# Graph layer on one core: degree counts by DVE and small transfers, bias added by DVE, low digit in two 16-bit operations, another order at the end

## The chip, the cores and the metric

The kernel runs on 1 core of one Trainium2 chip. Its metric is device time in microseconds (us), the median of a few runs. The engines are PE (matrix products, with PEld for its weight loads), DVE (vector), ACT (scalar and activation), POOL and SP; SP only issues transfers here. Every engine runs its own instruction stream in program order and waits on semaphores, so an instruction that waits holds back all that stands behind it on that engine.

## The reference, cut to what matters

6250 nodes of 128 features, 200000 edges sorted by destination.

```python
h = jnp.maximum(_layernorm(x, axis=-1), 0.0)
msg = jnp.einsum('ed,fd->ef', h[src], W_msg)
agg = jax.ops.segment_sum(msg, dst, num_segments=N)
deg = jax.ops.segment_sum(jnp.ones_like(dst, dtype=x.dtype), dst, num_segments=N)
agg = agg / jnp.maximum(deg, 1.0)[:, None]
out = jax.nn.relu(jnp.einsum('nd,fd->nf', h, W_self) + b_self + agg)
mu = jnp.mean(out, axis=-1, keepdims=True)
var = jnp.mean(jnp.square(out - mu), axis=-1, keepdims=True)
return x + (out - mu) * jax.lax.rsqrt(var + LN_EPS) * gamma + beta
```

## The kernel before, in words

**Steps and groups.** The sorted edges are cut into 1600 chunks of 125, the destination nodes into 3125 windows of 2. A step is one chunk seen from one window; there are 4724 steps, in 40 groups of 120 (the last has 50 columns of steps). A group is 12 pairs of 10 steps for PE and ACT, and 6 one-hot batches of 20 steps for DVE, which keeps a ring of 4 batches.

**The loop of a group g.** POOL gathers the group's edge rows (L435). ACT makes `codes` (L478, L480), which says for every edge of a step which of the window's two nodes it belongs to (1 or 2). PE turns the three planes of edge data and the codes into `tabs` by matmuls with an identity (`turn`, L1025 to L1029, issued in group g-1 after pair 2); ACT copies them out of PSUM (L487). DVE then forms, in `digits`, the one-hots of the source node's high and low digit (`high_oh` L889, `low_oh` L891; a node's place in its tile of 128 is 16 times the high digit plus the low digit), and in `onehots`, per batch, the product of the two (`oh_pairs` L903, read as fp8 by PE) and the one-hot of tile and slot (`oh_cell` L906). PE multiplies these two into `counts` (L1042), ACT copies them to the `slab` (L612), and during group g+1 PE multiplies the slab by the node features, 98 `products` (L1052) spread over pairs 1 to 11. DVE joins the sums of a window over its steps (`join`, L869, of group g-2, behind batch 3), PE applies W_msg (`rows_of`, L1073), ACT divides by the degree (`scale_rows`, L545) and POOL scatters the rows to `agg_rows` in DRAM (L443).

**Degrees.** In `group` DVE makes `slot_oh` from the codes plane of tabs (L917), PE counts the edges of each step in two matmuls with 2 columns of weights (`count_degs`, L1061, behind pair 2's products), DVE scans them along the steps (`scan_deg`, L857, behind batch 2, waiting for L1061), PE transposes the result (`turn_degs`, L1066, behind pair 6), and DVE takes the maximum with 1 and the reciprocal (L878 after batch 5, L882 in the next group).

**Self part and bias.** In groups 3 to 15 PE turns and multiplies two batches of two node tiles per group (`turn_h` L1082, `self_of` L1092), each started by a matmul with 3 rows of weights that lays the bias into PSUM (L1090). The three bf16 parts of the bias are made by DVE in group 2 (`split_bias`, L778 to L786, behind batch 0).

**Output.** Ten output batches of 4 tiles are streamed: the batch j loads what group `OB_GROUP[j]` scattered, then `add_self` (L838) three groups later, statistics and shift four, `out_ln` on ACT (L535) and `scale_out` on DVE (L845, L847) five groups later. The last five batches follow after group 39, by DVE alone with a square root by ACT (`last_add`, `last_ln`). SP issues the loads (L399) and stores (L405) of the output batches, the x tiles at the start (L358), the zeros for `agg_rows` (L389) and the packed chunk rows (L381).

## Time and profile before

| | us |
|---|---|
| median of 3 runs (787.67 to 788.7) | 788.17 |
| the profiled execution's own time | 789.33 |
| its span, first to last instruction | 787.5 |
| PE busy in the span | 708.2 |
| DVE busy | 715.5 |
| ACT busy | 604.1 |

The span lies 1.83 us inside the profiled execution's own time, and that execution is 1.16 us above the median. PE and DVE are both busy for about nine tenths of the span, so a mean says nothing on which of them sets the pace: that is read stretch by stretch. A PE busy time takes in modelled ends of overlapping matmuls, so the pace of PE is read from the starts of its instructions. Groups are told apart by the first tabs matmul (L1025) on PE and by `high_oh` (L889) on DVE, which each stand once in a group. In the rows of the timeline the first number is the start, the second the duration; a bracket at the end is the engine's idle time before it and what ended that.

### The profile page before, as it was taken

Reading aid. Unit: us, or ns where it says so; the run is one execution under the profiler, and the core shown is the slowest. Engines: PE = TensorE matmul, PEld = TensorE weight load, DVE = VectorE, ACT = ScalarE, POOL = GpSimd, SP = SyncE. Lnnn points to the kernel's source line nnn. Section 1 sums busy time; section 2 is a strip of 40 time slices with the busy share of each in tenths; the row PEclk is TensorE's granted clock in tenths of the full one; section 3 lists DMA queues with packets and bytes.
Section 4 is the critical chain, followed back from the end, with each engine's and each line's share of the span. In section 5 each row is a group of like instructions: output and inputs, shape, how many; then the busy total and the mean of one; then the engine's idle time right before and its main releaser. Section 6 shows DMA issues by size and latency. Waiting matters only on the chain.

```text
span 787.5 us, 21932 instructions
## 1 busy us (share of the span) xinstructions
PE 708.2 (90%) x9331; PEld 648.7 (82%) x9331; DVE 715.5 (91%) x1225; ACT 604.1 (77%) x863; POOL 185.0 (23%) x94
## 2 busy tenths in 40 slices
PE   1137899999999999999999999999999999999992
PEld 1126899999999999999999888898989888989881
DVE  5898998888888888789999999999999999999946
ACT  5598777777777777788788788887878888878741
POOL 1120233333333332222321111231132212210010
PEclk9999999999999999999999999999999999999996
DMA  8580000000000000000001010101010101011002
GB/s 224 151 254 16 9 16 13 12 12 13 13 13 13 13 13 17 14 14 14 27 22 41 14 45 22 33 28 36 14 41 15 46 25 30 28 35 34 14 16 66
DMA packets 31314, 29.06 MB, mean 37 GB/s; under 512 B 2458, under 2 KB 28283, under 8 KB 30991
## 3 DMA queue, kind: packets, MB, share of 16 engines
q1 hardware_dynamic: 26974, 17.91, 8.0%
q0 software_dynamic: 3840, 9.22, 4.1%
q8 instruction: 74, 1.21, 0.7%
q10 hardware_dynamic: 405, 0.54, 0.2%
q14 instruction: 21, 0.17, 0.1%
HBM read 15.74 MB, written 13.56 MB: 37 GB/s over the span
## 4 chain that ended last, share of the span: by engine, by line
PE 51%; DVE 29%; ACT 11%; issue 5%; DMA 3%; SPq 0%; POOLq 0%; DVEq 0%; ACTq 0%
PE p_main L1052 28%; PE p_cnt L1042 16%; DVE oh_cell L906 10%; ACT slab L612 6%; DVE oh_pairs L903 5%; DVE low_oh L891 5%; DVE high_oh L889 3%; PE p_misc L1092 2%; ACT o_in L535 2%; DVE stats L659 1%; PE p_main L1073 1%; ACT h_f L501 1%; ACT tabs L487 1%; DMA h_f<-in_dst 1%; DVE o_in L845 1%
## 5 line engine op out<-in xcount | busy, mean ns | idle before, releaser
L612 ACT ACTIVATE slab<-p_cnt 128x980 f16<-128x980 f32 x473 | 464.0, 990 | 145.5 <-PE p_cnt L1042 139.7
L1052 PE MATMUL p_main<-slab,h_hi 128*128 128x240 f16 (+1 forms) x1960 | 422.4, 264 | 0.8 <-ACT rows L545 0.8
L1052 PE MATMUL p_main<-slab,h_lo 128*128 128x240 f16 (+1 forms) x1960 | 422.3, 264 | 0.0
L1042 PE MATMUL p_cnt<-oh_cell,oh_pairs 125*128 125x98 f16 x4730 | 290.3, 209 | 39.7 <-DVE oh_cell L906 30.9
L1042 PEld LDWEIGHTS p_cnt<-oh_cell,oh_pairs 125*128 125x128 fp8e4 x4730 | 256.0, 99 | 55.6 <-DVE oh_cell L906 39.6
L906 DVE TENSOR_TENSOR oh_cell<-iota_cell,tabs 125x1960 f16<-125x1960 f16 (+1 forms) x237 | 276.3, 1166 | 0.0
L1052 PEld LDWEIGHTS p_main<-slab,h_hi 128*128 128x128 f16 x1960 | 190.5, 97 | 9.2 <-issue 1.0
L1052 PEld LDWEIGHTS p_main<-slab,h_lo 128*128 128x128 f16 x1960 | 190.5, 97 | 8.1
L903 DVE TENSOR_TENSOR oh_pairs<-high_oh,low_oh 125x1280 uint16<-125x1280 uint16 (+1 forms) x237 | 191.4, 808 | 0.0
L435 POOL DMA_INDIRECT edge_rows<-chunk_rows,chunk_of x38 | 122.6, 3226 | 267.5 <-ACT tabs L487 218.0
L443 POOL DMA_INDIRECT agg_rows<-rows,row_of x40 | 58.0, 1451 | 307.4 <-ACT rows L545 307.4
L891 DVE TENSOR_TENSOR low_oh<-iota_low,tabs 125x1920 fp8e4<-125x1920 f16 x40 | 85.8, 2146 | 0.0
L857 DVE TENSOR_TENSOR_SCAN deg_scan<-same_win,deg_scan,p_degs 2x120 f32<-2x120 f16 x39 | 17.5, 449 | 39.7 <-PE p_degs L1061 39.6
L889 DVE TENSOR_TENSOR high_oh<-iota_high,tabs 125x1920 uint16<-125x1920 f16 x40 | 45.9, 1147 | 0.0
L487 ACT ACTIVATE tabs<-p_misc 125x960 f16<-125x960 f32 x40 | 38.6, 964 | 0.2 <-PE p_misc L1029 0.2
L869 DVE TENSOR_TENSOR_SCAN sums<-same_win,sums,p_main 128x120 f32<-128x120 f16 (+1 forms) x78 | 30.9, 432 | 0.0
L1073 PE MATMUL p_main<-wm_t,sums 128*120 128x128 f32 (+1 forms) x160 | 25.2, 281 | 6.2 <-DVE sums L869 6.2
L545 ACT ACTIVATE rows<-p_main,deg_inv 120x128 f32<-120x128 f32 (+1 forms) x80 | 24.6, 363 | 5.1 <-PE p_main L1073 5.1
L1073 PEld LDWEIGHTS p_main<-wm_t,sums 128*120 128x120 f32 (+1 forms) x160 | 21.0, 189 | 6.7 <-DVE sums L869 6.5
L501 ACT ACTIVATE h_f<-x_f,shift,rstd 128x128 f32<-128x128 f32 x49 | 19.6, 490 | 1.7 <-DVE shift L673 1.7
L535 ACT ACTIVATE o_in<-o_in,shift,rstd 128x128 f32<-128x128 f32 x40 | 19.7, 493 | 0.0
L845 DVE TENSOR_TENSOR o_in<-o_in,gamma_bc 128x512 f32<-128x512 f32 x10 | 6.9, 693 | 12.4 <-ACT o_in L535 12.4
(156 smaller groups left out, 375.4 us busy)
## 6 DMA issues: line engine op xcount, KB each, us to landing
agg_rows<-zero_row SPq DMA_DIRECT2D x1, 3072.0 KB
x_f<-in_x SPq DMA_DIRECT2D x4, 640.0 KB, 12.7
o_in<-agg_rows SPq DMA_DIRECT2D x10, 256.0 KB, 2.9
out<-o_in SPq DMA_DIRECT2D x10, 256.0 KB, 3.3
chunk_rows<-slab SPq DMA_DIRECT2D x1, 1956.2 KB
same_win<-cont_rows SPq DMA_DIRECT2D x1, 1200.0 KB, 5.7
h_f<-in_dst SPq DMA_DIRECT2D x1, 781.2 KB
h_f<-in_src SPq DMA_DIRECT2D x2, 390.6 KB
```

The costliest lines, as they stand in the source:

```text
L435: gp.indirect_dma_start(out=edge_rows[:, g % 2, :], out_offset=None, in_=chunk_rows if rows is None else rows, in_offset=bass.IndirectOffs ...
L443: gp.indirect_dma_start(out=agg_rows, out_offset=bass.IndirectOffsetOnAxis(ap=row_of[0:steps, g:g + 1], axis=0), in_=rows[0:steps, g % 2, ...
L487: act.activation(tabs[:, g % 2, :, :, :], p_tabs.unsqueeze(3).to_broadcast([EC, 4, G, 2]), ACT.Copy).then_inc(tabs_ready, 1)
L535: ins = act.activation(o_in[:, slot(j), i, :], o_in[:, slot(j), i, :], ACT.Identity, scale=rstd[:, t:t + 1], bias=shift[:, t:t + 1])
L612: act.activation(slab[:, par, :, u * PS * WIN:(u + 1) * PS * WIN].rearrange("p t (b c) -> p b t c", b=2), p_cnt[:, u % 2, :, 0:US * MC].re ...
L889: v.tensor_tensor(high_oh[:, :, :, :], iota_high[:, :, :].unsqueeze(1).to_broadcast([EC, G, HIGH, 2]), tabs[:, par, 0, :, :].unsqueeze(2). ...
L891: v.tensor_tensor(low_oh[:, :, :].rearrange("p s (c e) -> p s c e", e=2), iota_low[:, :].rearrange("p (c e) -> p c e", e=2).unsqueeze(1).t ...
L903: v.tensor_tensor(oh_pairs[:, r, 0:steps, :].rearrange("p s (a b) -> p s a b", a=HIGH), high_oh[:, k, :, :].rearrange("p s a e -> p (s a) ...
L906: v.tensor_tensor(oh_cell[:, r, 0:steps, :].rearrange("p s (c e) -> p s c e", e=2), iota_cell[:, :].rearrange("p (c e) -> p c e", e=2).uns ...
L1042: mm = pe.matmul(o, oh_part[:, r, k, :], oh_cell[:, r, k, :].rearrange("p (t r) -> p t r", r=WIN), start=(s == 0), stop=(s == US - 1), ski ...
L1052: mm = pe.matmul(p_main[:, par, 0:cols], (h_hi, h_lo)[part][:, a, :], slab[:, par, a, 0:cols], start=(m == 0), stop=(m == 2 * NT - 1))
L1073: mm = pe.matmul(p_rows[0:steps, g % 2, q, :], sums[:, g % 2, q:steps * WIN:WIN], wm_t[:, :], start=True, stop=True)
```

## The change

Four things are changed.

*Low digit.* `low_oh` (one operation, 125x1920, fp8 out) is replaced by `low_eq` (125x960, f16: does half of the low digit equal one of 8 values) and `low_pairs` (125x960, 16 bit: that, times a value which has a byte of one in its lower or upper half). The value comes from a fourth plane of the edge rows, the lowest bit of the source, which ACT and DVE make at the start (one more operation for each half of the edges on either) and which PE's `turn` brings into tabs by two matmuls in place of one (`odd_ident`, `even_row`). A packed chunk row grows from 313 to 375 words.

*Degrees.* `slot_oh`, `count_degs` and `turn_degs` go. DVE compares `codes` itself (`slot_is`, 120x125 twice), sums along the edges (`slot_n`, a reduction) between the digits and batch 0; SP transposes the 240 numbers by two transfers of single elements (`turn_counts`) into `slot_t`; DVE scans them behind batch 3; SP transposes back by two more (`turn_degs`); maximum and reciprocal stand behind batches 0 and 1 of the next group. ACT waits for the counts before it overwrites `codes`.

*Bias.* The bias matmul and `split_bias` go; DVE adds the bias to four tiles of the self part at a time (`add_bias`, 13 times, behind batch 5 of groups 4 to 16).

*Orders.* SP loads x batches 2 to 4 after the first two gathers, and writes the zeros in three portions in groups 0 to 2. SP's loads and stores of the output batches are set between the small transfers of each group. At the end `rows_of` and `scale_rows` of group 37 come after pair 2 of group 39 (on PE and ACT), ACT's four `out_ln` of the tenth batch all come after pair 1, and DVE takes the joins of groups 38 and 39 later among the last batches.

```diff
     high_oh = sb("high_oh", [EC, G, HIGH, 2], U16)
-    low_oh = sb("low_oh", [EC, G, LOW], F8)
+    low_eq = sb("low_eq", [EC, G, LOW // 2], F16)
+    low_pairs = sb("low_pairs", [EC, G, LOW // 2], U16)
...
-            for b in range(1, NB):
-                if b == NB - 1:
-                    sp.wait_ge(padded, 1)
-                load_x(b)
-            sp.dma_start(bias_in[:, :], b_self.rearrange("(a d) -> a d", a=1).to_broadcast([3, D])).then_inc(bias_landed, 16)
+            load_x(1)
 
             sp.wait_ge(cont_turned, 1)
             sp.dma_start(cont_rows, cont_t[:, :]).then_inc(cont_stored, 16)
+            sp.wait_ge(gathered[0], 16)
+            sp.wait_ge(gathered[1], 16)
+            sp.wait_ge(padded, 1)
+            for b in range(2, NB):
+                load_x(b)
             sp.wait_ge(cont_stored, 16)
             sp.dma_start(same_win[:, :], cont_rows.rearrange("(a g) k -> a (g k)", a=1).to_broadcast([128, NG * G])).then_inc(same_landed, 16)
-            sp.wait_ge(gathered[0], 16)
...
+            def turn_counts(g):
+                sp.wait_ge(slots_counted, g + 1)
+                for q in range(WIN):
+                    sp.dma_start(slot_t[q:q + 1, g % 2, :], slot_n[:, g % 2, q:q + 1]).then_inc(counts_turned, 16)
+
+            def turn_degs(g):
+                sp.wait_ge(deg_scanned, g + 1)
+                if g >= 2:
+                    sp.wait_ge(deg_max_done, g - 1)
+                for q in range(WIN):
+                    sp.dma_start(deg_rows[:, g % 2, q:q + 1], deg_scan[q:q + 1, g % 2, :]).then_inc(degs_turned, 16)
+
+            with nc.allow_non_contiguous_dma(reason="one element per step"):
+                for g in range(NG):
+                    turn_counts(g)
+                    for j in range(STREAMED):
+                        if g == OB_GROUP[j] + 3:
+                            load_out(j)
+                    turn_degs(g)
+                    if g < 3:
+                        zero_rows(g)
+                    for j in range(STREAMED):
+                        if g == OB_GROUP[j] + 5 and g < NG - 1:
+                            store_out(j)
+            for j in range(STREAMED, STREAMED + 2):
+                load_out(j)
             for j in range(NOB):
-                store_out(j)
-                if j + 2 < NOB:
-                    load_out(j + 2)
+                if OB_GROUP[j] + 5 >= NG - 1:
+                    store_out(j)
+                    if STREAMED + 2 <= j + 3 < NOB:
+                        load_out(j + 3)
...
+                if g >= 1:
+                    act.wait_ge(slots_counted, g)
...
-                    if u == (10 if pairs == PPG else pairs - 1) and g >= 2:
+                    if u == (10 if pairs == PPG else 2) and g >= 2:
...
+                        if g == OB_GROUP[j] + 5 and pairs < PPG and u == 1:
+                            for i in range(out_batches[j][1]):
+                                out_ln(j, i)
+                        if g == OB_GROUP[j] + 5 and pairs == PPG and first <= u < first + out_batches[j][1]:
                             out_ln(j, u - first)
+                    if pairs < PPG and u == 3:
+                        out_std(STREAMED)
 
             for g in range(NG - 1):
                 group(g)
             group(NG - 1, LP)
-            out_std(STREAMED)
+            out_std(STREAMED + 1)
             scale_rows(NG - 2)
-            out_std(STREAMED + 1)
             out_std(STREAMED + 2)
             scale_rows(NG - 1, LG)
             for j in range(STREAMED + 3, NOB):
...
+            def add_bias(q):
+                t = slice(4 * q, min(4 * q + 4, NT))
+                v.wait_ge(self_copied, min(2 * q + 2, len(self_batches)))
+                if q == 0:
+                    v.wait_ge(bias_landed, 16)
+                v.tensor_tensor(h_f32[:, t, :], h_f32[:, t, :], bias_bc[:, :].unsqueeze(1).to_broadcast([NP, t.stop - t.start, D]), ALU.add).then_inc(biased, 1)
...
+            def see_slots(g):
+                v.wait_ge(slots_ready, g + 1)
+                for q in range(WIN):
+                    last = v.tensor_scalar(slot_is[:, q, :], codes[:, :], q + 1.0, None, ALU.is_equal)
+                last.then_inc(slots_seen, 1)
+
+            def count_slots(g):
+                v.wait_ge(slots_seen, g + 1)
+                v.tensor_reduce(slot_n[:, g % 2, :], slot_is[:, :, :], mybir.AxisListType.X, ALU.add).then_inc(slots_counted, 1)
...
+                v.tensor_tensor(low_eq[:, :, :].rearrange("p s (c e) -> p s c e", e=2),
+                                iota_low[:, :].rearrange("p (c e) -> p c e", e=2).unsqueeze(1).to_broadcast([EC, G, LOW // 4, 2]),
+                                tabs[:, par, 1, :, :].unsqueeze(2).to_broadcast([EC, G, LOW // 4, 2]), ALU.is_equal).then_inc(low_eq_ready, 1)
                 v.tensor_tensor(high_oh[:, :, :, :], iota_high[:, :, :].unsqueeze(1).to_broadcast([EC, G, HIGH, 2]),
                                 tabs[:, par, 0, :, :].unsqueeze(2).to_broadcast([EC, G, HIGH, 2]), ALU.is_equal)
-                v.tensor_tensor(low_oh[:, :, :].rearrange("p s (c e) -> p s c e", e=2),
-                                iota_low[:, :].rearrange("p (c e) -> p c e", e=2).unsqueeze(1).to_broadcast([EC, G, LOW // 2, 2]),
-                                tabs[:, par, 1, :, :].unsqueeze(2).to_broadcast([EC, G, LOW // 2, 2]), ALU.is_equal, saturate=False).then_inc(halves_ready, 1)
-
-            low_pairs = low_oh[:, :, :].rearrange("p s c -> p (s c)").bitcast(U16).rearrange("p (s c) -> p s c", s=G)
+                v.wait_ge(low_eq_ready, g + 1)
+                v.tensor_tensor(low_pairs[:, :, :].rearrange("p s (c e) -> p s c e", e=2),
+                                low_eq[:, :, :].rearrange("p s (c e) -> p s c e", e=2),
+                                tabs[:, par, 3, :, :].unsqueeze(2).to_broadcast([EC, G, LOW // 4, 2]), ALU.mult).then_inc(halves_ready, 1)
...
-                if g >= 1:
-                    v.wait_ge(deg_mm, g)
-                for q in range(WIN):
-                    last = v.tensor_scalar(slot_oh[:, q, :], tabs[:, par, 3, :, 0], q + 1.0, None, ALU.is_equal)
-                last.then_inc(slot_ready, 1)
+                see_slots(g)
                 digits(g)
-                if g >= 1:
-                    invert_deg(g - 1)
+                count_slots(g)
                 v.wait_ge(halves_ready, g + 1)
                 for b in range(batches):
                     onehots(g, b, min(BS, steps - b * BS))
+                    if b == 0 and g >= 1:
+                        max_deg(g - 1)
+                    if b == 1 and g >= 1:
+                        invert_deg(g - 1)
                     if g == 0:
                         first_group(b)
                     if g == 1 and b in (1, 3):
                         low_part(3 + b // 2)
-                    if g == 2 and b == 0:
-                        split_bias()
                     if 4 <= g < 14 and b == 4:
                         add_beta(g - 4)
                     if b == 1:
                         for j in range(STREAMED):
                             if g == OB_GROUP[j] + 4:
                                 out_stats(j)
-                    if b == min(2, batches - 1):
+                    if b == 5 and 0 <= g - SELF_FROM - 1 < NBIAS:
+                        add_bias(g - SELF_FROM - 1)
+                    if b == (5 if g == 0 else min(3, batches - 1)):
...
+            for j in range(STREAMED):
+                if OB_GROUP[j] + 5 == NG - 1:
+                    scale_out(j)
             last_add(STREAMED)
-            join(NG - 2)
+            max_deg(NG - 1)
             last_ln(STREAMED)
+            invert_deg(NG - 1)
             last_add(STREAMED + 1)
             last_ln(STREAMED + 1)
+            join(NG - 2)
             last_add(STREAMED + 2)
+            last_ln(STREAMED + 2)
             join(NG - 1, LG)
-            last_ln(STREAMED + 2)
...
-                pe.matmul(p_tabs[:, 3, :], codes[:, :], ident16[:, :], start=True, stop=True).then_inc(tabs_mm, 1)
+                pe.matmul(p_tabs[:, 3, :], halves[:, 3, :], odd_ident[:, :], start=True, stop=False)
+                pe.matmul(p_tabs[:, 3, :], even_row[:, :], ones_sq[:, :], start=False, stop=True).then_inc(tabs_mm, 1)
...
-            def count_degs(g):
-                pe.wait_ge(slot_ready, g + 1)
-                if g >= 1:
-                    pe.wait_ge(deg_max_done, g)
-                for r in range(WIN):
-                    mm = pe.matmul(p_deg, slot_sel[:, r, :], slot_oh[:, r, :], start=(r == 0), stop=(r == WIN - 1))
-                mm.then_inc(deg_mm, 1)
-
-            def turn_degs(g):
-                pe.wait_ge(deg_scanned, g + 1)
-                pe.transpose(p_degr, deg_scan[:, g % 2, :], ident[0:WIN, 0:WIN]).then_inc(degr_mm, 1)
...
-                if n == 0:
-                    pe.wait_ge(bias_ready, 1)
-                pe.matmul(p_out[:, 0:k * D], ones_bf[:, :], bias_3[:, 0:k, :].rearrange("p k d -> p (k d)"), start=True, stop=False, skip_group_check=True)
                 for j in range(k):
-                    mm = pe.matmul(p_out[:, j * D:(j + 1) * D], h_t[:, n % 2, j, :], ws_t[:, :], start=False, stop=True, skip_group_check=True)
+                    mm = pe.matmul(p_out[:, j * D:(j + 1) * D], h_t[:, n % 2, j, :], ws_t[:, :], start=True, stop=True)
...
-                deg_at, degr_at, rows_at = (2, 6, 9) if pairs == PPG else (1, pairs - 1, pairs - 1)
+                rows_at = 9 if pairs == PPG else 2
```

On **DVE**, from batch 5 of group 22 to the end of batch 0 of group 23, before (`low_oh` is the one-hot of the low digit, `slot_oh` the input of the degree matmuls):

```order
L847 TENSOR_TENSOR o_in<-o_in,x_f 128x512
L903 TENSOR_TENSOR oh_pairs<-high_oh,low_oh 125x1280
L906 TENSOR_TENSOR oh_cell<-iota_cell,tabs 125x1960
L878 TENSOR_SCALAR deg_max<-p_degs 120x2
L917 TENSOR_SCALAR slot_oh<-tabs 125x120 x2
L889 TENSOR_TENSOR high_oh<-iota_high,tabs 125x1920
L891 TENSOR_TENSOR low_oh<-iota_low,tabs 125x1920
L882 RECIPROCAL deg_inv<-deg_max 120x2
L903 TENSOR_TENSOR oh_pairs<-high_oh,low_oh 125x1280
```

and now (`slot_is` and `slot_n` count the edges of each slot):

```order
L886 TENSOR_TENSOR o_in<-o_in,x_f 128x512
L955 TENSOR_TENSOR oh_pairs<-high_oh,low_pairs 125x1280
L958 TENSOR_TENSOR oh_cell<-iota_cell,tabs 125x1960
L892 TENSOR_SCALAR slot_is<-codes 120x125 x2
L939 TENSOR_TENSOR low_eq<-iota_low,tabs 125x960
L942 TENSOR_TENSOR high_oh<-iota_high,tabs 125x1920
L945 TENSOR_TENSOR low_pairs<-low_eq,tabs 125x960
L897 TENSOR_REDUCE slot_n<-slot_is 120x2
L955 TENSOR_TENSOR oh_pairs<-high_oh,low_pairs 125x1280
L958 TENSOR_TENSOR oh_cell<-iota_cell,tabs 125x1960
L928 TENSOR_SCALAR deg_max<-deg_rows 120x2
```

The wide `low_oh` is gone, two operations of half its width stand around `high_oh`, a reduction stands ahead of batch 0, and the maximum stands behind it.

On **PE**, in group 5 behind pair 6 (`p_degs` is the degree's PSUM tile, `bias` the split bias), before:

```order
L1052 MATMUL p_main<-slab,h_hi 128x240
L1066 MATMUL p_degs<-ident,deg_scan 120x2
L1090 MATMUL p_misc<-bias,ones_bf 128x256
L1092 MATMUL p_misc<-ws_t,h_t 128x128 x2
L1042 MATMUL p_cnt<-oh_cell,oh_pairs 128x49x2 x10
```

and now:

```order
L1106 MATMUL p_main<-slab,h_hi 128x240
L1131 MATMUL p_misc<-ws_t,h_t 128x128 x2
L1096 MATMUL p_cnt<-oh_cell,oh_pairs 128x49x2 x10
L1106 MATMUL p_main<-slab,h_lo 128x240
```

The transpose and the bias matmul are gone from between products and self matmul.

On **DVE**, after group 39, around the join of group 38 (`sums`; `mv`, `rstd` and `gamma_bc` belong to `last_ln` of one of the last five batches, and the sum with `h_f` is the next batch's `last_add`), before:

```order
L659 BN_STATS stats<-o_in 128x6 x2
L662 BN_AGGR mv<-stats 128x2 x2
L664 TENSOR_SCALAR mv<-mv 128x2
L869 SCALAR_TENSOR_TENSOR sums<-same_win,sums,p_main 128x120 x2
L970 RECIPROCAL rstd<-std 128x2
L973 SCALAR_TENSOR_TENSOR o_in<-o_in,mv,gamma_bc 128x128 x2
L977 SCALAR_TENSOR_TENSOR o_in<-o_in,rstd,x_f 128x128 x2
```

and now:

```order
L703 BN_AGGR mv<-stats 128x2 x2
L705 TENSOR_SCALAR mv<-mv 128x2
L1018 RECIPROCAL rstd<-std 128x2
L1021 SCALAR_TENSOR_TENSOR o_in<-o_in,mv,gamma_bc 128x128 x2
L1025 SCALAR_TENSOR_TENSOR o_in<-o_in,rstd,x_f 128x128 x2
L919 SCALAR_TENSOR_TENSOR sums<-same_win,sums,p_main 128x120 x2
L877 TENSOR_TENSOR o_in<-o_in,h_f 128x256
```

Before, the join of group 38 stands inside the first of the last five batches; now it stands between the second and the third, and that of group 39 between the third and the fourth.

## Rows read from the trace of the kernel before

**Rows 1.** Busy time by stretch (windows view): us, then each engine's busy us; first line names columns.

```profile
core 0: us, PE busy (x) PEld busy (x) DVE busy (x) ACT busy (x) POOL busy (x), PEclk, DMA share, GB/s
116.00:305.00 189.00, 189.00 (x2455) 172.96 (x2454) 164.09 (x222) 146.88 (x210) 61.50 (x21) 1.00 0.05 13
...
429.40:499.80 70.40, 68.27 (x923) 62.43 (x921) 69.69 (x113) 57.74 (x80) 12.26 (x8) 1.00 0.11 31
...
764.90:787.50 22.60, 6.02 (x104) 5.28 (x101) 16.39 (x64) 2.25 (x9) 2.97 (x3) 0.74 0.25 67
```

**Rows 2.** Timeline, PE: first tabs matmul (L1025) of five groups; start us, us, engine, line.

```profile
109.25 0.27 PE L1025 MATMUL p_misc<-ident,edge_rows 120*125 120x120 f16 x1
...
316.39 0.27 PE L1025 MATMUL p_misc<-ident,edge_rows 120*125 120x120 f16 x1
...
386.35 0.27 PE L1025 MATMUL p_misc<-ident,edge_rows 120*125 120x120 f16 x1
...
420.10 0.27 PE L1025 MATMUL p_misc<-ident,edge_rows 120*125 120x120 f16 x1
...
736.48 0.27 PE L1025 MATMUL p_misc<-ident,edge_rows 120*125 120x120 f16 x1
```

**Rows 3.** Timeline, PE, group 5: degree matmuls, tabs matmuls, first counts after them.

```profile
146.71 0.27 PE L1061 MATMUL p_degs<-slot_oh,slot_sel 125*2 125x120 f16 x2
146.91 0.27 PE L1025 MATMUL p_misc<-ident,edge_rows 120*125 120x120 f16 x1
...
147.18 0.22 PE L1029 MATMUL p_misc<-ident,codes 120*125 120x120 f16 x1
147.24 0.39 PE L1042 MATMUL p_cnt<-oh_cell,oh_pairs 125*128 125x98 f16 x5
```

**Rows 4.** Timeline, PE, group 5: products, degree transpose, bias, self matmul.

```profile
152.76 0.27 PE L1052 MATMUL p_main<-slab,h_lo 128*128 128x240 f16 x1
152.86 0.27 PE L1052 MATMUL p_main<-slab,h_hi 128*128 128x240 f16 x1
153.06 0.21 PE L1066 MATMUL p_degs<-ident,deg_scan 2*120 2x2 f32 x1
153.14 0.26 PE L1090 MATMUL p_misc<-bias,ones_bf 3*128 3x256 bf16 x1
153.34 0.49 PE L1092 MATMUL p_misc<-ws_t,h_t 128*128 128x128 f32 x2
```

**Rows 5.** Timeline, DVE, start of group 22: digits and first one-hot batch.

```profile
446.61 1.16 DVE L889 TENSOR_TENSOR high_oh<-iota_high,tabs 125x1920 uint16<-125x1920 f16 x1
447.68 2.16 DVE L891 TENSOR_TENSOR low_oh<-iota_low,tabs 125x1920 fp8e4<-125x1920 f16 x1
...
449.87 0.82 DVE L903 TENSOR_TENSOR oh_pairs<-high_oh,low_oh 125x1280 uint16<-125x1280 uint16 x1
450.62 1.17 DVE L906 TENSOR_TENSOR oh_cell<-iota_cell,tabs 125x1960 f16<-125x1960 f16 x1
```

**Rows 6.** Timeline, DVE, group 2: first instruction of the bias split.

```profile
86.33 0.21 DVE L778 CAST bias<-bias_in 3x128 bf16<-3x128 f32 x1
```

**Rows 7.** Timeline, PE, group 2: counts after the bias stretch, with idle time.

```profile
90.69 0.40 PE L1042 MATMUL p_cnt<-oh_cell,oh_pairs 125*128 125x98 f16 x5 [2.11 <-DVE oh_cell L906]
```

**Rows 8.** Timeline, DVE, end: gamma product, join 38, join 39, last batch's add.

```profile
764.90 0.69 DVE L845 TENSOR_TENSOR o_in<-o_in,gamma_bc 128x512 f32<-128x512 f32 x1 [9.72 <-ACT o_in L535]
...
768.23 0.82 DVE L869 TENSOR_TENSOR_SCAN sums<-same_win,sums,p_main 128x120 f32<-128x120 f16 x2
...
775.42 0.53 DVE L869 TENSOR_TENSOR_SCAN sums<-same_win,sums,p_main 128x50 f32<-128x50 f16 x2
...
782.80 0.29 DVE L838 TENSOR_TENSOR o_in<-o_in,h_f 128x128 f32<-128x128 f32 x1 [2.09 <-DMA o_in<-agg_rows]
```

**Rows 9.** Timeline, POOL, end: the last scatter.

```profile
778.68 0.92 POOL L443 DMA_INDIRECT agg_rows<-rows,row_of  x1 [6.29 <-ACT rows L545]
```

**Rows 10.** Waits view, SP queue: who waited for whom: us in total, times, longest.

```profile
SPq L373 <- DMA cont_rows<-cont_t: 3.4, 1, 3.4
```

140 lines of the change are left out of this document (64 added, 76 removed).

## The prediction

> **What bounds the kernel now.** I read the windows first, because the shares of the whole span (708.2 us PE, 715.5 us DVE) name no bound. In the stretch of groups with self work PE is busy for 189.00 of 189.00 us and DVE for 164.09; in four streamed groups DVE is busy for 69.69 of 70.40 us and PE for 68.27; behind the last group DVE has 16.39 of 22.60 us and PE 6.02 [rows 1]. The granted clock is 1.00 (2.4 GHz) in both loop stretches [rows 1]. So there are three stages: PE sets the pace up to about 420 us, DVE from there to the end of the loop, and then a chain through all engines.
>
> The starts of the first tabs matmul give the periods [rows 2]. From 109.25 to 316.39 there are 11 intervals of 18.83 us; a twelfth of this length follows, then one with a single self tile, then four without, which end at 420.10. The last two of these, from 386.35, take 16.88 each. From 420.10 to 736.48 there are 18, of 17.58 us on average. Single matmuls show what a period is made of. Two products start 0.10 apart, but the transpose that follows a product starts 0.20 behind it [rows 4]; the tabs matmul ahead of the counts is worth 0.06, although the counts carry a wait [rows 3]. On DVE `high_oh` takes 1.07 us from start to start for 1920 16-bit elements, `low_oh` 2.19 with what follows it for as many with an fp8 output, and `oh_pairs` 0.75 for 1280 [rows 5]. At the end DVE waits 9.72 us for ACT before the gamma product at 764.90 [rows 8].
>
> **PE's part.** *Degree matmuls:* the two take 0.20 to the next instruction [rows 3], and I add 0.09, since they follow a product as the transpose does (0.20 where the next product would start 0.10 later): 0.29 saved. *Transpose:* from product to self matmul 0.48 pass now (152.86 to 153.34), with transpose and bias between [rows 4]; at the pitch of products 0.11 would be left, so 0.37 goes in a group with self work, and 0.24 for the transpose alone. *Second bias matmul:* 0.20 to the self matmul [rows 4] and 0.09 of entry: 0.29. *The sixth tabs matmul* costs 0.06 [rows 3]. A full self group saves 0.29 + 0.37 + 0.29 - 0.06 = 0.89, the one with one tile 0.29 + 0.37 - 0.06 = 0.60, a group without 0.29 + 0.24 - 0.06 = 0.47. If the entry after a product stays with whatever comes next, these are 0.62, 0.42 and 0.28.
>
> For the seventeen intervals to 420.10 that is 12 x 0.89 + 0.60 + 4 x 0.47 = **13.2 us** (9.0 if the entry stays). It counts in full while DVE is hidden. DVE had 18.83 - 164.09/189 x 18.83 = 2.5 us to spare per group; it now gains `add_bias`, 512 f32 elements a partition, 0.69 as the gamma product has [rows 8], and loses 0.56 (next part): 16.5 us of work against a new PE period of 17.9. Without this cover `add_bias` would cost 13 x 0.69 = 9 us.
>
> **DVE's part.** From `high_oh` to the first `oh_pairs` 3.26 us pass now [rows 5], the reciprocal among them. *Low digit:* `low_eq` and `low_pairs` have 960 16-bit elements each; by the slope of 1.07 for 1920 and 0.75 for 1280 that is 0.59 each. The wait of `low_pairs` for `low_eq` lies behind `high_oh` and costs nothing. *Reduction:* no row shows one. It reads 250 elements; 128 f32 elements took 0.29 and 512 took 0.69 [rows 8], so 250 would take 0.42, less some 0.08 of overlap with the next one: 0.34. Its bounds are 0.2 (the shorter of these two rows, less overlap) and 0.82 (two scans of 120 elements, [rows 8]); I take 0.34, since a reduction is nearer to a plain read than to a scan. *slot_is* does for codes what `slot_oh` did for tabs, and the reciprocal, about 0.11, only moves. New: 0.59 + 1.07 + 0.59 + 0.34 + 0.11 = 2.70, a saving of **0.56 us per group** (0.08 to 0.70 by the reduction).
>
> In the streamed groups DVE has 69.69 / 4 = 17.42 us of work and 0.18 idle [rows 1]. After: 16.86, or 16.88 with a little of the idle time. PE is next at 16.88 - 0.47 = 16.41, so DVE still sets the pace. 18 x (17.58 - 16.88) = 12.6, and 0.4 in the last group: **13.0 us** (8 to 17: the reduction dearer; the floor of PE nearly reached).
>
> **The small transfers.** SP sends the counts of a group over after `slot_n`, and DVE asks for them behind batch 3. Between lie four one-hot batches of 0.75 + 1.08 = 1.83 us (`oh_cell` is 1.17 long and overlaps by 0.09, as `high_oh` does) [rows 5]: 7.3 us of cover. On the way back the cover is batches 4 and 5, the digits and batch 0, over 8 us. If DVE waited there, all one-hots behind it and so PE would wait too. No row shows a transfer of single elements within SBUF. The nearest is the wait of SP's queue for the transfer of a turned table into DRAM, 3.4 us [rows 10]. SP runs in order, so a load or store ahead of a small transfer that waits for its data delays it; the stores wait for DVE's own work of the group before, and the loads stand behind the counts. I take it as hidden, at a price of nothing. The Trainium skill speaks against such transfers: "DMA: Bandwidth & Descriptors", Rules for kernel authors, says that a non-contiguous last dimension becomes one descriptor per element and that small transfers are mostly overhead. The same page (Anatomy of one DMA) gives a fixed cost of about 2.0 us, with which the cover would hold; no run here shows either figure yet.
>
> **The start.** In group 2 the bias split begins at 86.33 on DVE [rows 6], and PE's next counts at 90.69 come after 2.11 us of waiting for `oh_cell` [rows 7]; this stall goes. The degree matmuls of groups 1 and 2 give 0.9. Two more operations on DVE and on ACT at the packing, each about as long as a 1.07 us one, put group 0 back by some 0.5, since ACT works beside DVE. x batches 2 to 4 and the zeros come later in SP's queue, where I see no one waiting. Sum **2.5 us** (0 to 4).
>
> **The end.** `out_ln` of the tenth batch comes early now, so DVE can start its gamma product when the join of group 37 is done, at 764.90 - 9.72 = 755.2 at the earliest [rows 8]; I take 756.5, as ACT has its copies to make. Up to the join of 38 DVE has 3.3 us as before (764.90 to 768.23), then the rest of one batch and all of the next, which now come ahead of it. Between 768.23 and 775.42 lie a join (0.82) and two batches, so about 3.2 a batch; the rest of a batch and a batch make 4.4. 756.5 + 3.3 + 4.4 = 764.2. Then the join, 0.82, and one batch, 3.4 with its wait for the square root: join 39 at 768.5, against 775.42. What follows it (the last scatter at 778.68 [rows 9], the load for which DVE waits 2.09 us, the last batch at 782.80 [rows 8]) keeps its 12.1 us. That gives 6.9; since ACT's four `out_ln` put the last slab copies back, I take **6 us** (3 to 8).
>
> **The sum.** 2.5 + 13.2 + 13.0 + 6 = 34.7. The profiled execution goes from a span of 787.5 to 752.8 and from 789.33 to 754.6; it stood 1.16 above the median, which goes from 788.17 to **753.5 us**.
>
> **Rivals.**
>
> *The small transfers are late (slower).* If the round of semaphore, SP, two transfers and semaphore takes L us, DVE stalls by e = L - 7.3 in each group. The 18 streamed groups have no slack and the other 17 about 1.4, so the kernel is as slow as before where 18 e + 17 (e - 1.4) = 34.7, at e = 1.7, L = 9.0. At L = 10 it costs 18 x 2.7 + 17 x 1.3 = 71 us, and the time is 824. For it: 480 single elements a group, on the queue that carries the loads. Against it: 3.4 us for a turned table [rows 10].
>
> *Removed matmuls give back only a pitch.* If each is worth 0.06 as the tabs matmul, and the bias 0.10 as a product of 240 columns, a self group saves 0.12 + 0.06 + 0.20 - 0.06 = 0.32 and one without 0.12; up to 420.10 that is 12 x 0.32 + 0.2 + 4 x 0.12 = 4.5 in place of 13.2: 762.2. Against it: 0.48 from product to self matmul, of which two such pitches explain less than half [rows 4]. By the Trainium skill ("TensorE: Matmul & The Clock Gate", Back-to-back issue gap: columns over 2.4 GHz and 2.5 ns, when warm) 120 columns would be worth 0.0525 and 256 0.109, close to this rival's prices; the row of 0.48 disagrees with it.
>
> *The low digit's operations keep the rate of `low_oh`.* 2.19 less 0.11 for 1920 elements is 1.08 ns each; two of 960 then take 1.04 each, 0.9 more in all, and DVE loses 0.34 a group in place of gaining 0.56. The streamed stage then runs at 17.8: 16.2 later, 769.7; the PE stage still has 0.5 of cover. Against it: all operands have 16 bits, as those of `high_oh`.
>
> *The end gives nothing*, because SP's stores and loads stand in one line and hold the last batches' loads: 759.5.
>
> *The start is slower*, since x batches come later by the 3.4 us of such a transfer [rows 10]: 759.4.
>
> **How the numbers follow.** Forecast 66 in 100, pitch only 10, nothing at the end 8, low digit 7, slow start 4, late transfers 5. The forecast's own bounds, which do not all fall on one side, reach from 746 to 761. The range 746 to 767 takes in the second, third and fifth case and leaves out the low digit, the late transfers and some 5 in 100 of the forecast: 17 in 100. About 0.2% (1.6 us) is what a measurement of this kernel can tell from no change. All but the late transfers are faster by more: 0.93, 0.02 within, 0.05 slower.
>
> **What would show it.** The first tabs matmul every 17.9 us with self work, every 16.4 without and every 16.9 streamed; no matmul but products and self ones around pair 6; `low_eq` and `low_pairs` about 0.65 us long and `slot_n` about 0.4; no idle time of DVE ahead of the degree scan or of `deg_max`; no wait of PE in group 2; a gap of a few us, not 9.7, ahead of the last gamma product, and join 39 some 12 us before the end. A wait of DVE for `slot_t` or `deg_rows` in each group would make the prediction wrong; so would a clock below 1.00 in the loop.

## The result and the profile after

The changed kernel takes **752.98 us** (median; 751.33 to 753.16, 4 runs) against 788.43 (787.67 to 789.47, 4 runs): a ratio of 0.9545, 95% interval 0.9527 to 0.9562. The forecast was 753.5. The profiled execution took 753.16 us with a span of 751.4.

The stages are cut at the same places as in [rows 2]. First the starts of the first tabs matmul, on PE's timeline after (start, duration, engine, line):

```profile
106.53 0.22 PE L1078 MATMUL p_misc<-ident,edge_rows 120*125 120x120 f16 x1
...
318.83 0.22 PE L1078 MATMUL p_misc<-ident,edge_rows 120*125 120x120 f16 x1
...
400.93 0.22 PE L1078 MATMUL p_misc<-ident,edge_rows 120*125 120x120 f16 x1
...
707.83 0.22 PE L1078 MATMUL p_misc<-ident,edge_rows 120*125 120x120 f16 x1
```

| stage (span of the profiled execution) | before, us | after, us | change | forecast |
|---|---|---|---|---|
| start, to the tabs matmul at 109.25 / 106.53 | 109.25 | 106.53 | -2.7 | -2.5 |
| 17 PE-bound periods, to 420.10 / 400.93 | 310.85 | 294.40 | -16.5 | -13.2 |
| 18 streamed periods, to 736.48 / 707.83 | 316.38 | 306.90 | -9.5 | -12.6 |
| last group and end | 51.0 | 43.5 | -7.5 | -6.4 |
| span | 787.5 | 751.4 | -36.1 | -34.7 |

So the sum is right to 1.4 us (0.5 us by the medians), but two of its terms are 3 us off and cancel. The experiments are mainly about these two, and about the small transfers on which the forecast's only slow rival stood. No run takes the changes at the start apart.

The windows of after, as in [rows 1], over twelve periods with self work and over the whole streamed stage:

```profile
core 0: us, PE busy (x) PEld busy (x) DVE busy (x) ACT busy (x) POOL busy (x), PEclk, DMA share, GB/s
106.53:318.83 212.30, 212.30 (x2883) 204.28 (x2881) 193.77 (x298) 176.48 (x254) 53.07 (x24) 1.00 0.07 16
400.93:707.83 306.90, 298.44 (x4106) 280.50 (x4105) 297.64 (x537) 258.24 (x361) 60.37 (x35) 1.00 0.13 33
```

and the streamed stage of before, whole:

```profile
420.10:736.48 316.38, 307.17 (x4142) 281.56 (x4140) 311.94 (x501) 259.74 (x360) 64.04 (x35) 1.00 0.11 30
```

PE is still never idle in the first, and DVE now works 193.77 of 212.30 us there: its cover held, with `add_bias` in it. In the streamed stage DVE's work fell from 311.94 / 18 = 17.33 to 297.64 / 18 = 16.54 us a group (0.79, where 0.56 was forecast), but its idle time rose from 4.4 to 9.3 us (0.25 to 0.51 a group, where next to none was forecast). The granted clock is 1.00 (2.4 GHz) in both stretches.

On PE, group 5, behind pair 2 and behind pair 6 (the counterparts of [rows 3] and [rows 4]):

```profile
141.81 0.27 PE L1106 MATMUL p_main<-slab,h_hi 128*128 128x240 f16 x1
141.92 0.22 PE L1078 MATMUL p_misc<-ident,edge_rows 120*125 120x120 f16 x1
...
142.20 0.22 PE L1083 MATMUL p_misc<-ones_sq,even_row 120*125 120x120 f16 x1
142.26 0.21 PE L1096 MATMUL p_cnt<-oh_cell,oh_pairs 125*128 125x98 f16 x1
...
147.88 0.27 PE L1106 MATMUL p_main<-slab,h_hi 128*128 128x240 f16 x1
147.99 0.62 PE L1131 MATMUL p_misc<-ws_t,h_t 128*128 128x128 f32 x4
148.44 0.26 PE L1096 MATMUL p_cnt<-oh_cell,oh_pairs 125*128 125x98 f16 x2
```

The tabs matmul starts 0.11 behind the product, the last one is worth 0.06, and the self matmul starts 0.11 behind its product: the 0.20 entries of [rows 3, 4] have gone with the instructions that had them. The self matmuls (x4 in the trace) now take 0.45 (147.99 to 148.44). Before they took 0.54:

```profile
153.34 0.71 PE L1092 MATMUL p_misc<-ws_t,h_t 128*128 128x128 f32 x4
153.88 0.25 PE L1042 MATMUL p_cnt<-oh_cell,oh_pairs 125*128 125x98 f16 x2
```

On DVE, group 24, the digits (the counterpart of [rows 5]):

```profile
460.73 0.65 DVE L939 TENSOR_TENSOR low_eq<-iota_low,tabs 125x960 f16<-125x960 f16 x1
461.29 1.15 DVE L942 TENSOR_TENSOR high_oh<-iota_high,tabs 125x1920 uint16<-125x1920 f16 x1
462.36 0.65 DVE L945 TENSOR_TENSOR low_pairs<-low_eq,tabs 125x960 uint16<-125x960 f16 x1
462.93 0.41 DVE L897 TENSOR_REDUCE slot_n<-slot_is 120x2 f32<-120x250 f16 x1
463.25 0.82 DVE L955 TENSOR_TENSOR oh_pairs<-high_oh,low_pairs 125x1280 uint16<-125x1280 uint16 x1
```

`low_eq` takes 0.56 from start to start, `low_pairs` 0.57, the reduction 0.32 (0.59, 0.59 and 0.34 were forecast). From the first of them to `oh_pairs` 2.52 us pass, against 3.26 with the reciprocal, which is worth 0.07. There is no idle time ahead of the degree scan or of `deg_max` in the streamed stage. What DVE waits for there is (waits view: total us, times, longest):

```profile
DVE o_in L877 <- DMA o_in<-agg_rows: 6.7, 8, 2.1
DVE o_in L884 <- ACT o_in L571: 1.4, 3, 0.8
```

`add_self` waits for its load in 8 of the 9 streamed groups that have one. The longest chain, scatter on POOL, load on SP, sum on DVE:

```profile
465.68 2.28 POOL L475 DMA_INDIRECT agg_rows<-rows,row_of  x1 [8.79 <-ACT rows L581]
...
471.06 0.37 SPq L407 DMA_DIRECT2D o_in<-agg_rows  x1
...
473.89 0.69 DVE L877 TENSOR_TENSOR o_in<-o_in,h_f 128x512 f32<-128x512 f32 x1 [2.05 <-DMA o_in<-agg_rows]
```

The load goes out 5.4 us behind the start of the scatter, and lands 2.8 later. In group 22 of before the load went out at 455.02, 3.2 us behind the start of its scatter, and no sum of the streamed stage waited for a load for longer than 0.14 us; eight of the nine landed 0.2 to 1.0 us ahead of their sum:

```profile
451.86 1.57 POOL L443 DMA_INDIRECT agg_rows<-rows,row_of  x1 [8.93 <-ACT rows L545]
```

The end, on DVE (the counterpart of [rows 8]):

```profile
725.33 0.69 DVE L884 TENSOR_TENSOR o_in<-o_in,gamma_bc 128x512 f32<-128x512 f32 x1 [0.28 <-issue]
...
735.22 0.81 DVE L919 TENSOR_TENSOR_SCAN sums<-same_win,sums,p_main 128x120 f32<-128x120 f16 x2
...
739.34 0.52 DVE L919 TENSOR_TENSOR_SCAN sums<-same_win,sums,p_main 128x50 f32<-128x50 f16 x2
743.23 0.42 DVE L877 TENSOR_TENSOR o_in<-o_in,h_f 128x256 f32<-128x256 f32 x1 [3.38 <-DMA o_in<-agg_rows]
```

The gamma product waits 0.28 instead of 9.72 us, join 39 starts 12.1 us before the end as before, and a new wait of 3.38 for a load stands behind it, where the last batches now come sooner than their rows.

### The profile page after: what moved, and what is told of

Its sections match the earlier page's. It is cut to its first block, busy times and chain, and to the rows that moved or that the text cites. A ratio compares the mean times of both kernels' runs of the same rounds, so it can differ in the third digit from the quotient of the medians.

```text
span 751.4 us, 22013 instructions
## 1 busy us (share of the span) xinstructions
PE 680.0 (91%) x9226; PEld 644.8 (86%) x9226; DVE 694.5 (92%) x1312; ACT 604.7 (80%) x866; POOL 151.6 (20%) x92
## 4 chain that ended last, share of the span: by engine, by line
PE 69%; DVE 13%; ACT 7%; DMA 6%; issue 5%; SPq 0%; POOLq 0%; DVEq 0%
PE p_main L1106 41%; PE p_cnt L1096 23%; DVE oh_cell L958 3%; DMA agg_rows<-rows,row_of 3%; ACT slab L649 3%; DVE oh_pairs L955 3%; DMA o_in<-agg_rows 2%; PE p_main L1115 2%; ACT h_f L534 1%; PE p_misc L1131 1%; DMA h_f<-in_dst 1%; DVE stats L700 1%; DVE low_pairs L945 1%; PE p_misc L1124 1%; DVE o_in L884 1%
## 5 line engine op out<-in xcount | busy, mean ns | idle before, releaser
L955 DVE TENSOR_TENSOR oh_pairs<-high_oh,low_pairs 125x1280 uint16<-125x1280 uint16 (+1 forms) x237 | 191.5, 808 | 23.0 <-PE p_cnt L1096 22.4
L467 POOL DMA_INDIRECT edge_rows<-chunk_rows,chunk_of x38 | 86.4, 2275 | 257.4 <-ACT tabs L520 202.6
L475 POOL DMA_INDIRECT agg_rows<-rows,row_of x40 | 60.9, 1523 | 313.7 <-ACT rows L581 313.7
L945 DVE TENSOR_TENSOR low_pairs<-low_eq,tabs 125x960 uint16<-125x960 f16 x40 | 25.9, 647 | 0.0
L939 DVE TENSOR_TENSOR low_eq<-iota_low,tabs 125x960 f16<-125x960 f16 x40 | 25.8, 646 | 0.0
L877 DVE TENSOR_TENSOR o_in<-o_in,h_f 128x512 f32<-128x512 f32 (+2 forms) x15 | 8.8, 588 | 15.8 <-DMA o_in<-agg_rows 15.8
```

The lines of the kernel that those rows point to most:

```text
L467: gp.indirect_dma_start(out=edge_rows[:, g % 2, :], out_offset=None, in_=chunk_rows if rows is None else rows, in_offset=bass.IndirectOffs ...
L475: gp.indirect_dma_start(out=agg_rows, out_offset=bass.IndirectOffsetOnAxis(ap=row_of[0:steps, g:g + 1], axis=0), in_=rows[0:steps, g % 2, ...
L945: v.tensor_tensor(low_pairs[:, :, :].rearrange("p s (c e) -> p s c e", e=2), low_eq[:, :, :].rearrange("p s (c e) -> p s c e", e=2), tabs[ ...
L955: v.tensor_tensor(oh_pairs[:, r, 0:steps, :].rearrange("p s (a b) -> p s a b", a=HIGH), high_oh[:, k, :, :].rearrange("p s a e -> p (s a) ...
```

## The experiments

All ratios are against the kernel before, measured beside each variant on the same chip; the times are medians. The changed kernel itself, run again beside two of the last three variants of the loop (`add_self` behind batch 5, and the small operation), took 754.38 us (751.13 to 755.92, ratio 0.9552, interval 0.9530 to 0.9574), so 1 to 2 us between two variants say little unless the trace shows them.

> The changed kernel once more, for comparison with the others of this call on the same chip: 752 to 754; streamed stage 306 to 308 us, with DVE's wait at add_self 6 to 9 us.

Its streamed stage took 307.7 us, with 7.4 us of waits at `add_self`: the waits are no accident of one execution. The two long ones (2.05 and 1.70 us in the first execution) stand at the same two sums again, with 2.25 and 2.07.

### What a matmul with few rows costs PE

One matmul more ahead of the self matmuls, all zeros, with 3 rows or with 128:

```diff
+                pe.matmul(p_out[:, 0:k * D], no_w[:, :], no_b[:, 0:k, :].rearrange("p k d -> p (k d)"), start=True, stop=False, skip_group_check=True)
                 for j in range(k):
-                    mm = pe.matmul(p_out[:, j * D:(j + 1) * D], h_t[:, n % 2, j, :], ws_t[:, :], start=True, stop=True)
+                    mm = pe.matmul(p_out[:, j * D:(j + 1) * D], h_t[:, n % 2, j, :], ws_t[:, :], start=False, stop=True, skip_group_check=True)
```

> The changed kernel with one matmul more ahead of each of the 25 groups of self matmuls, as the bias matmul was: 256 columns, 3 rows of weights, all zero. In the trace of before a product, the bias matmul, and the first two self matmuls stood 0.20, 0.20 and 0.21 apart; in the changed kernel the product and the first two self matmuls stand 0.10 and 0.11 apart. Theory (a matmul with few rows delays itself, the one behind it and the next): 0.39 each, 25 x 0.39 = 9.6 us more than the changed kernel's 753.0, so 762.6. Rival (only a pitch): 25 x 0.11 = 2.7 us, 755.7.

> The same added matmul with 128 rows of zero weights instead of 3, all else equal. Theory (the few rows are what costs): 0.10 to 0.11 each, as a product, 2.7 us, 755.7. Rival (it is the extra matmul or the accumulation that costs): 0.39 each, the time of the run with 3 rows, 762.6.

Measured: 768.59 us with 3 rows (ratio 0.9744, 0.9728 to 0.9760), 760.51 with 128 (0.9634, 0.9609 to 0.9660). Both are slower than the theory said, so the periods have to decide. Groups with self work take 17.69 us in the changed kernel, 18.49 with 3 rows and 17.90 with 128: 0.40 and 0.105 for each added matmul, as the theory had it (0.39 and 0.10 to 0.11). The rest of the profiled executions lies in the streamed stage, which holds no added instruction (310.0 and 311.7 us, against 306.9): DVE waits longer for loads there (9.8 and 11.0 us, against 6.7). The execution profiled with 3 rows took 766.57 us, the least of its four; where the others lost 2 us more is open. PE with 3 rows, then with 128:

```profile
149.61 0.27 PE L1110 MATMUL p_main<-slab,h_hi 128*128 128x240 f16 x1
149.81 0.28 PE L1134 MATMUL p_misc<-no_b,no_w 3*128 3x256 bf16 x1
150.02 0.71 PE L1136 MATMUL p_misc<-ws_t,h_t 128*128 128x128 f32 x4
150.57 0.21 PE L1100 MATMUL p_cnt<-oh_cell,oh_pairs 125*128 125x98 f16 x1
```

```profile
148.24 0.27 PE L1110 MATMUL p_main<-slab,h_hi 128*128 128x240 f16 x1
148.34 0.27 PE L1134 MATMUL p_misc<-no_b,no_w 128*128 128x256 bf16 x1
148.45 0.61 PE L1136 MATMUL p_misc<-ws_t,h_t 128*128 128x128 f32 x4
148.90 0.25 PE L1100 MATMUL p_cnt<-oh_cell,oh_pairs 125*128 125x98 f16 x2
```

With 3 rows the matmul starts 0.20 behind the product, the next 0.21 behind it, and the four self matmuls take 0.55; with 128 rows 0.10, 0.11 and 0.45. The columns are the same: few rows delay the matmul, the one behind it, and one further start.

The degree instructions, as idle work (two matmuls with 2 columns of weights behind pair 2, a transpose of 2 rows behind pair 6):

```diff
+                    if u == (2 if pairs == PPG else 1):
+                        for r in range(WIN):
+                            pe.matmul(p_degs[0:WIN, 256:256 + G], ones_sq[:, 0:WIN], odd_ident[:, :], start=(r == 0), stop=(r == WIN - 1))
                     if u == 2 and g + 1 < NG:
                         turn(g + 1)
+                    if u == (6 if pairs == PPG else pairs - 1):
+                        pe.transpose(p_degs[0:G, 384:384 + WIN], ident[0:WIN, 0:G], ident[0:WIN, 0:WIN])
```

> The changed kernel with three idle PE instructions a group where the degree ones stood: two matmuls of 120 columns with 2 columns of weights behind pair 2, and a transpose of 2 rows behind pair 6; nobody waits for them. Theory (few rows or columns of weights delay the instruction and the ones behind it): 0.29 + 0.05 and 0.24, 0.58 for each PE-bound group, so a self group of 18.27 and a group without self work of 16.93; 17 x 0.58 = 10 us, and 0 to 3 in the streamed groups; 763 to 766. Rival (only a pitch of 0.06 each): 17 x 0.17 = 3 us, 756.

Measured: 771.67 us (0.9788, 0.9771 to 0.9805). A self group takes 18.36 (0.67 more; 0.58 expected), one without 16.93 (0.58 more, as expected). The stage of the 17 PE-bound periods grew by 11.1 us, the streamed one by 5.0, where 0 to 3 were expected: PE's 16.93 now stands above DVE's 16.54 in every second group, which makes some 3 us, and the waits for loads grew to 11.6. Behind pair 2, and behind pair 6:

```profile
144.18 0.27 PE L1106 MATMUL p_main<-slab,h_hi 128*128 128x240 f16 x1
144.37 0.27 PE L1149 MATMUL p_degs<-odd_ident,ones_sq 120*2 120x120 f16 x2
144.57 0.27 PE L1078 MATMUL p_misc<-ident,edge_rows 120*125 120x120 f16 x1
144.67 0.22 PE L1079 MATMUL p_misc<-ident,edge_rows 120*125 120x120 f16 x1
...
150.78 0.21 PE L1153 MATMUL p_degs<-ident 2*120 2x2 f32 x1
150.93 0.71 PE L1131 MATMUL p_misc<-ws_t,h_t 128*128 128x128 f32 x4
```

The pattern is the same: 0.19 of entry, 0.20 for the pair, and 0.10 instead of 0.06 up to the second tabs matmul. The two costs don't add up: 0.80 for the bias and 0.67 for the degrees, less 0.06 for the sixth tabs matmul, make 1.41 a self group, and the change gained 1.14. The missing 0.27 is what transpose and bias shared before. Alone, the transpose costs 0.33 here: it starts 0.19 behind the product, the self matmuls 0.15 behind it, and these take 0.55, in place of 0.11 and 0.45. With the bias matmul's 0.40 that would be 0.73. Next to each other behind pair 6 the two cost 0.46 (0.20 + 0.08 + 0.20 by [rows 4] and 0.54, in place of 0.11 and 0.45).

### Where the streamed stage's gain went

Without the small transfers (the degrees are left out; SP's other orders stay):

```diff
                 sp.wait_ge(slots_counted, g + 1)
-                for q in range(WIN):
-                    sp.dma_start(slot_t[q:q + 1, g % 2, :], slot_n[:, g % 2, q:q + 1]).then_inc(counts_turned, 16)
```

(and the same for `deg_rows`; DVE's waits for them go.)

> The changed kernel without the 160 small transfers of single elements: the degrees are left out (a constant stands in for them), SP still waits and issues its loads and stores in the same order. In the changed kernel DVE waits 6.7 us in 8 streamed groups for the load of an output batch, and a scatter takes 5.3 us from issue to landing against 3.1 before. Theory (the small transfers hold up the scatter that the load waits for): scatters land in about 3.1 us again, the waits at add_self go, 6 us less, 747. Rival (the load is late because DVE now reaches add_self earlier): scatters and waits stay, within 1 us of 753.

Measured: 752.51 us (0.9550, 0.9527 to 0.9573). My theory fell: the time is that of the changed kernel, and most of the waits stay:

```profile
DVE o_in L875 <- DMA o_in<-agg_rows: 5.2, 8, 0.9
```

They are regular now, 0.5 to 0.9 each; gone is the irregular part, the two waits of 1.7 to 2.1 us, which are 0.6 and 0.7 here. Six of the eight scatters ahead of these loads still take 2.26 to 2.29 us on POOL, as six of eight did in the changed kernel.

`add_self` later:

```diff
                         if g >= 2:
                             join(g - 2)
+                    if b == min(4, batches - 1):
                         for j in range(STREAMED):
                             if g == OB_GROUP[j] + 3:
                                 add_self(j)
-                    if b == min(4, batches - 1):
                         for j in range(STREAMED):
                             if g == OB_GROUP[j] + 4:
```

(with 5 in place of 4, in a condition of its own, in the second of the two kernels.)

> The changed kernel with add_self one batch of one-hots later (behind batch 4 in place of batch 3), 1.8 us more for the load. Theory (the wait of DVE for the load is the whole idle time that the streamed groups got): DVE's wait for the load goes from 6.7 us to under 1, the mean streamed period from 17.05 to about 16.7, 6 us less, 747. Rival (PE or ACT sets the pace there, and the idle time only moves): streamed period and time stay, 753.

> The changed kernel with add_self two batches later (behind batch 5). Behind batch 4 the regular waits were gone, and one of 5.1 us, behind a scatter of 4.6 us, was left. Theory (a later place covers that too): no wait of DVE for a load above 3.5 us, streamed stage 303 to 305 us, 750 to 751.5. Rival (what is left of the wait comes from elsewhere): 752 to 753, as the changed kernel.

Behind batch 4: 751.82 us (0.9526, 0.9510 to 0.9542). The regular waits are gone, but two are left, one of them 5.1 us long, behind a scatter that took POOL 4.59 us:

```profile
DVE o_in L877 <- DMA o_in<-agg_rows: 5.5, 2, 5.1
```

```profile
398.04 4.59 POOL L475 DMA_INDIRECT agg_rows<-rows,row_of  x1 [8.65 <-ACT rows L581]
```

Behind batch 5: 752.96 us (0.9546, 0.9533 to 0.9559), no gain. No load is waited for, but DVE now comes to `scale_out` before ACT has finished, in all 9 streamed groups that have one; the wait has only changed its partner, as the rival said in its own way:

```profile
DVE o_in L884 <- ACT o_in L571: 9.5, 9, 2.2
```

Why the scatter takes 2.28 us: set beside DVE's rows, it ends 1.0 us after the start of DVE's next small f32 operation. The one above (465.68 to 467.96) has `deg_inv` at 466.97:

```profile
465.88 1.17 DVE L958 TENSOR_TENSOR oh_cell<-iota_cell,tabs 125x1960 f16<-125x1960 f16 x1
466.97 0.15 DVE L932 RECIPROCAL deg_inv<-deg_max 120x2 f32<-120x2 f32 x1
```

This holds for all 18 scatters of the streamed stage, the short ones too, in the changed kernel and without the small transfers. It is not peculiar to small operations: in the 12 groups with self work the scatter takes 1.10 us and ends 1.0 us after the start of an `oh_cell`, and in the kernel before 33 of the first 37 scatters end 1.0 us after the start of the first DVE operation that begins after them. What is new in the long ones (9 of the 18 in the changed kernel) is that they pass one over: an `oh_cell` starts 0.15 to 0.21 us after them (here 465.88), and they end 1.0 us after the start of the small operation behind it. So the next kernel puts such an operation where the scatter comes:

```diff
                                 low_pairs[:, k, :].unsqueeze(2).to_broadcast([EC, steps, HIGH, LOW // 2]), ALU.mult)
+                if 1 <= b <= 2:
+                    v.tensor_scalar(spare[:, 2 * g + b - 1, :], slot_max[:, :].to_broadcast([G, WIN]), 1.0, None, ALU.max)
```

> The changed kernel with one small f32 operation of DVE (120x2, about 0.07 us of its time, no semaphore) between oh_pairs and oh_cell of batches 1 and 2. In the changed kernel and in the run without small transfers the scatters of the streamed groups that a load waits for take 2.28 us on POOL, and end 1.0 us after the start of the next small f32 operation of DVE (deg_max or deg_inv). Theory (POOL's scatter gets on where DVE's row of 16-bit one-hots is broken by such an operation): these scatters take 1.0 to 1.5 us, the loads go out about 0.8 us earlier, DVE's wait at add_self falls from 6.7 to 2 to 3 us; 36 x 0.07 = 2.5 us are paid for it: 750 to 752. Rival (the small operation has no part in it): scatters and waits stay, 2.5 us more, 755.5.

Measured: **750.39 us** (0.9515, 0.9502 to 0.9528), the lowest median here, 4.0 us under the changed kernel run beside it, whose interval begins at 0.9530, and 2.6 under its first median. The same scatter, the small operation on DVE, and the waits at `add_self`:

```profile
465.55 1.21 POOL L476 DMA_INDIRECT agg_rows<-rows,row_of  x1 [8.79 <-ACT rows L582]
```

```profile
465.76 0.16 DVE L960 TENSOR_SCALAR spare<-slot_max 120x2 f32<-120x2 f32 x1
```

```profile
DVE o_in L878 <- DMA o_in<-agg_rows: 2.1, 3, 1.2
```

The scatter takes 1.21 in place of 2.28 us and ends again 1.0 after the small operation; the load goes out 2.7 us behind its start; the waits fall from 6.7 to 2.1. That the small operation ends the long scatters is shown: it starts 0.21 us after the scatter, where the `oh_cell` that was passed over started 0.20 after it. Why that `oh_cell` was passed over is not shown: before, the scatter at 451.86 took 1.57 us among one-hots of the same two shapes and ended 1.0 us after the start of the `oh_cell` at 452.44.

> The changed kernel with the small f32 operation between oh_pairs and oh_cell of batches 1 and 2, and with add_self behind batch 4. With the small operation alone DVE still waited 2.1 us for loads (once 1.2 behind a late load) and the kernel took 750.39. Theory (the later place covers the rest): no wait of DVE for a load above 0.3 us in the streamed stage but perhaps the first, 0 to 2 us less, 748.5 to 750.5. Rival (DVE then waits for ACT's out_ln at scale_out instead, as with add_self behind batch 5, where these waits were 9.5 us): 751 to 753.

Both together (the two diffs above): 750.64 us (0.9512, 0.9496 to 0.9527), the same as with the small operation alone. No load is waited for in the streamed stage, which takes 303.7 us, 16.87 a group; DVE waits 2.7 us for ACT at `scale_out` instead of 1.0.

### The low digit, the end, and the round of the small transfers

The low digit as one operation again, with `low_eq` left out too (its plane now holds half the digit, so this kernel's one-hots mark other nodes):

```diff
-                v.tensor_tensor(low_pairs[:, :, :].rearrange("p s (c e) -> p s c e", e=2),
-                                low_eq[:, :, :].rearrange("p s (c e) -> p s c e", e=2),
-                                tabs[:, par, 3, :, :].unsqueeze(2).to_broadcast([EC, G, LOW // 4, 2]), ALU.mult).then_inc(halves_ready, 1)
+                v.tensor_tensor(low_oh[:, :, :].rearrange("p s (c e) -> p s c e", e=2),
+                                iota_low[:, :].rearrange("p (c e) -> p c e", e=2).unsqueeze(1).to_broadcast([EC, G, LOW // 2, 2]),
+                                tabs[:, par, 1, :, :].unsqueeze(2).to_broadcast([EC, G, LOW // 2, 2]), ALU.is_equal, saturate=False).then_inc(halves_ready, 1)
```

> The changed kernel with the low digit again as one operation of 1920 elements with an fp8 output (the fourth plane is still made and turned, and unused). Theory (DVE sets the pace of the streamed groups, and the low digit's two operations took about 0.94 us a group off it): DVE's work per streamed group goes from 16.5 to about 17.5 us, the 18 streamed periods from 17.05 to 17.8, the groups with self work stay at 17.69; 13 us more, 766. Rival (the loads or PE set the pace there, so that DVE's saving is worth little): under 4 us more, below 757.

Measured: 766.44 us (0.9722, 0.9706 to 0.9738). The streamed stage grew to 317.8 us, the self groups stayed at 17.69:

```profile
401.95:719.75 317.80, 300.47 (x4106) 280.21 (x4105) 314.81 (x520) 258.05 (x360) 67.26 (x35) 1.00 0.13 32
```

314.81 / 18 = 17.49 us of work a group, as expected. DVE sets the pace there, and the waits for loads are gone, since DVE is later.

The end in the order of before (on PE, ACT and DVE, with SP as now):

```diff
             last_add(STREAMED)
             max_deg(NG - 1)
+            join(NG - 2)
             last_ln(STREAMED)
             invert_deg(NG - 1)
             last_add(STREAMED + 1)
             last_ln(STREAMED + 1)
-            join(NG - 2)
             last_add(STREAMED + 2)
+            join(NG - 1, LG)
             last_ln(STREAMED + 2)
-            join(NG - 1, LG)
```

(and `rows_of`, `scale_rows` of group 37 behind the last pair, `out_ln` one after each of pairs 1 to 4, ACT's square roots where they stood.)

> The changed kernel with the orders of before at the end on PE, ACT and DVE (rows_of and scale_rows of group 37 behind the last pair of group 39, out_ln of the tenth batch after pairs 1 to 4, the joins of groups 38 and 39 inside the first and the third of the last batches; SP's order as now). From the first tabs matmul of group 39 to the end 51.0 us passed before and 43.5 now. Theory (the orders are what shortened the end): about 50.5 us again, 7 more, 760. Rival (the end is shorter because the last group itself is): 1 us more, 754.

Measured: 758.27 us (0.9623, 0.9605 to 0.9640), and 49.95 us from group 39's tabs matmul to the end: the orders on these three engines are worth 6.4 of the 7.5 us. What SP's order gives is not shown.

Four times the transfers of the counts:

```diff
                 for q in range(WIN):
                     sp.dma_start(slot_t[q:q + 1, g % 2, :], slot_n[:, g % 2, q:q + 1]).then_inc(counts_turned, 16)
+                for r in range(3):
+                    for q in range(WIN):
+                        sp.dma_start(slot_t2[q:q + 1, g % 2, r, :], slot_n[:, g % 2, q:q + 1]).then_inc(counts_turned, 16)
```

> The changed kernel with four times the small transfers of the counts (each is sent to three spare places too, and DVE waits for all 8), the way back as now. SP issued the 2 transfers in 1.7 us, 0.4 us after the reduction; 8 would take 6.7, and the scan stands 7.3 us behind the reduction. Theory (the 2 transfers are back with some 3 us to spare; beyond the cover DVE pays for every us): the last lands 0.4 + 6.7 + about 2 = 9.1 us after the reduction, DVE waits 1.8 us for slot_t in each streamed group: 18 x 1.8 = 32 us, a few in the others; about 785 to 790. Rival (the transfers run beside each other and issue costs SP alone): no wait of DVE for slot_t, within 3 us of 753.

Measured: 769.29 us (0.9755, 0.9739 to 0.9771). SP and DVE in one group:

```profile
501.76 1.67 SPq L420 DMA_DIRECT2D slot_t<-slot_n  x2
503.48 5.03 SPq L423 DMA_DIRECT2D slot_t<-slot_n  x6
```

```profile
501.33 0.40 DVE L901 TENSOR_REDUCE slot_n<-slot_is 120x2 f32<-120x250 f16 x1
...
509.87 0.46 DVE L911 TENSOR_TENSOR_SCAN deg_scan<-same_win,deg_scan,slot_t 2x120 f32<-2x120 f16 x1 [0.71 <-DMA slot_t<-slot_n]
```

SP takes 6.75 us for 8 transfers, 0.84 each, and the scan starts 1.36 us after the last was issued, 8.1 us after the reduction's end: DVE waits 0.71 here and 10.0 us in 11 streamed groups. Behind the streamed stage it waits 3.6 us more for them, and its waits for loads in that stage grow from 6.7 to 9.8; together these are 16.7 us, and this kernel is 16.3 slower than the changed one. So the mechanism of the slow rival is real, and the two transfers of the change are far from it: 2 x 0.84 + 1.4 = 3.1 us against 7.3 of cover. My figure of 32 us for this kernel came from 2 us for the landing and from DVE waiting in all 18 groups.

## Why the prediction was right, step by step

- **The start** (-2.5; -2.7): right in its sum. Group 2's stall went with the bias split: the period behind the first tabs matmul of group 2 is 2.7 us shorter, and the next one 0.5, by the degree matmuls. That the packing costs half a microsecond is not shown: this tabs matmul starts 0.55 us later than before, but in other profiled kernels with the same start it lies anywhere from 0.15 earlier to 1.1 later.
- **PE's term** (-13.2; -16.5): right in kind, too small. A self group gained 1.14 us (0.89 forecast), one without 0.52 (0.47), the one with a single tile 0.69 (0.60). The step that failed is the one that ended each price at the next instruction's start. The matmul after that is late as well: by 0.09 behind either bias matmul (0.54 against 0.45 for four self matmuls), by 0.05 behind the degree matmuls. 2 x 0.09 + 0.05 = 0.23, of the 0.25 that was missing. The lower bound, that the entry stays with whatever follows the product, is refuted by the 0.11 in the trace of after; the rival of a mere pitch is refuted by the run with 128 rows, where the same 256 columns cost 0.105 instead of 0.40.
- **DVE's term** (-12.6; -9.5): two steps, one too small and one missed. The work fell by 0.79 us a group instead of 0.56: the chain of the digits gave 0.67 (3.26 less 2.52 and 0.07), each new operation being a few hundredths cheaper than its slope; 0.05 of the other 0.12 is `slot_is`, 0.21 for its two operations against 0.26 for those of `slot_oh`; the rest I can't place. The missed step is the load. I wrote that the loads "stand behind the counts" and looked no further; a faster DVE comes to `add_self` before the load of the output batch has landed, and waits 6.7 us in 8 groups. Most of it (4.6 us) went with the small operation that shortens the scatter ahead of the load, 2.28 us on POOL against 1.57 before; a smaller part was gone without the small transfers (6.7 to 5.2 us: the two long waits became regular ones). The forecast's 0.70 us a group was 0.56 of work and 0.14 of idle time, which was to vanish; the measured 0.53 is 0.79 of work less 0.26 of idle time that came on top. Without a wait for a load (both together) the stage takes 16.87 us a group, the two small operations' own 0.14 among them, so the 16.88 of the forecast was there to be had.
- **The small transfers** (nothing): right for the path on which they were suspected. No wait of DVE for `slot_t` or `deg_rows`, 3.1 us of round against 7.3; leaving them out left the time as it was, within the scatter of the runs (752.51 and 752.98). On the loads' path they were not free: without them the two irregular waits went. The wait of 3.4 us in [rows 10] was the right size for the round. The Trainium skill ("DMA: Bandwidth & Descriptors", Anatomy of one DMA) gives the fixed cost of about 2.0 us for DMAs that GpSimd issues. These are issued by SP, and with four times as many the scan starts 2.2 us after the start of the last issue (0.84 + 1.36), which is close to that figure. The warning of the Trainium skill against such transfers (the same page, Rules for kernel authors) shows up on SP, which takes 0.84 us for each.
- **The end** (-6.4 with the last group; -7.5): right, with luck inside. The orders are worth 6.4 us by the run that undoes them; join 39 keeps its 12.1 us to the end, as the forecast said. But on the way there two errors cancel. Counted from group 39's tabs matmul, the gamma product comes 10.9 us sooner than before (8.4 forecast, and 0.4 for the last group), since the join of group 37 ahead of it comes 1.5 sooner and the wait is 0.28 where 1.3 was allowed for; and join 38 starts 9.9 us behind the gamma product (7.7 forecast), with a wait of 1.61 for a load on the way.
- That the total came out within 1.4 us of the span is partly luck: +3.3 and -3.1 cancelled.

## What to carry to other kernels

When an engine gets faster, list what it waits for without idle time now, loads with 0 to 1 us of slack above all: those waits are what the gain turns into. A matmul with very few rows or columns of weights is to be priced up to the second instruction behind it, not by its own pitch, and two such next to each other were cheaper here than apart (0.46 against 0.73 us). A transfer that looks costly but has cover is best judged by multiplying it until it shows.

## What the runs showed of the hardware that I had not expected

- A matmul of 256 columns costs 0.40 us with 3 rows of weights and 0.105 with 128, at a granted clock of 1.00 (2.4 GHz).
- POOL's scatter took 1.0 to 2.3 us in the loop, now and then over 4 (4.59 with `add_self` behind batch 4), and ended 1.0 us after the start of one of DVE's operations. The long ones passed over the start of a one-hot and ended 1.0 us after that of the next small f32 operation; a small operation put there made them short. The Trainium skill ("SBUF — State Buffer", Who interferes with whom) has DVE and GpSimd share a port pair: there a tensor_tensor with both inputs in SBUF contends with GpSimd's reads, but did not stall descriptor generation. Here the row of one-hots, all of them tensor_tensor, went with scatters of 2.28 us, and one small operation among them with 1.21; which of the two the scatter waits for no run shows.
- A transfer of 120 single elements within SBUF holds SP for 0.84 us, and was waited for until 1.4 us past the end of its issue.
